# Four changes of order and operands in a two-layer transformer on one core: the context copy, one row of minima, layer 0's content products, and the tile that they read

**Profiler page.** The page is one execution under the profiler, slowest core; times in us unless marked ns, Lnnn a source line. Parts: engine busy times, 40 slices in busy tenths (PEclk is TensorE's granted clock), DMA queues, the critical chain, the costliest instruction groups (busy, mean ns, idle before and its releaser), DMA issues.

```text
span 2557.3 us, 44772 instructions
## 1 busy us (share of the span) xinstructions
PE 2170.4 (85%) x15656; PEld 1305.7 (51%) x15656; DVE 1775.3 (69%) x4849; ACT 1745.4 (68%) x3533; POOL 731.5 (29%) x731
## 2 busy tenths in 40 slices
PE   4588888888888989889898898888888888987987
PEld 1255545455454645456455564545645464544644
DVE  4486686767876677766777668676786767874493
ACT  4376677766777667766677676776676765874764
POOL 1100372014610246003540037201371024600372
PEclk8589999999989999899998999999998999998999
DMA  7763323444244341533326332344324344151010
GB/s 252 307 202 145 152 97 133 140 185 170 78 149 146 147 165 63 195 154 135 133 81 209 145 149 100 133 144 176 159 90 146 132 173 161 67 198 34 14 59 5
DMA packets 121808, 352.92 MB, mean 138 GB/s; under 512 B 11112, under 2 KB 21488, under 8 KB 104944
## 3 DMA queue, kind: packets, MB, share of 16 engines
q1 hardware_dynamic: 121584, 350.06, 36.7%
HBM read 146.07 MB, written 169.87 MB: 124 GB/s over the span
## 4 chain that ended last, share of the span: by engine, by line
PE 51%; ACT 19%; DVE 14%; issue 9%; POOL 1%; DMA 1%; SPq 0%; DVEq 0%; ACTq 0%; POOLq 0%
PE ps L1446 6%; PE ps L1620 5%; PE ps L1531 4%; PE ps L1533 4%; PE ps L1532 4%; PE ps L1459 4%; PE ps L1568 4%; ACT v L856 3%; DVE ps L1092 3%; ACT pt L928 3%; PE ps L1606 3%; PE ps L488 2%; PE ps L1631 2%; DVE pt L1204 2%; PE ps L533 2%
## 5 line engine op out<-in xcount | busy, mean ns | idle before, releaser
L856 ACT ACTIVATE v<-ps,mx 128x512 f32<-128x512 f32 x416 | 277.5, 691 | 96.0 <-DVE mx L1092 95.4
L1446 PE MATMUL ps<-k_ident,v 128*128 128x128 f32 x1664 | 251.1, 298 | 39.0 <-ACT v L856 14.1
L928 ACT ACTIVATE pt<-pt,mn 128x128 f32<-128x128 f32 (+3 forms) x512 | 279.6, 551 | 0.0
L1446 PEld LDWEIGHTS ps<-k_ident,v 128*128 128x128 f32 x1664 | 199.7, 152 | 150.8 <-ACT v L856 53.9
L813 POOL TENSOR_TENSOR pt<-pt 128x512 f16<-128x512 f32 x128 | 150.0, 1174 | 441.4 <-ACT pt L1009 441.4
L786 POOL TENSOR_SCALAR pt<-pt,inv 128x128 f32<-128x128 f32 (+1 forms) x256 | 199.0, 789 | 225.3 <-DVE inv L1213 225.3
L1092 DVE CUSTOM_DVE_ANT_0 ps<-ps,work 128x512 f32<-128x512 f32 x352 | 235.2, 713 | 32.7 <-PE ps L1432 32.7
L1204 DVE CUSTOM_DVE_ANT_0 pt<-ps,k_mask_s 128x128 f32<-128x128 f32 (+3 forms) x512 | 231.8, 482 | 31.5 <-PE ps L1568 28.4
L533 PE MATMUL ps<-pz,qv 128*128 128x128 f16 (+2 forms) x768 | 187.5, 271 | 53.3 <-ACT ext L548 16.1
L1606 PE MATMUL ps<-k_ident,pt 128*128 128x128 f32 x1280 | 213.4, 298 | 20.2 <-DVE ext L1226 14.3
L538 PE MATMUL ps<-pz,qv 128*128 128x128 f16 (+2 forms) x768 | 188.5, 270 | 42.3 <-ACT ext L548 11.6
(11 more groups left out here) (214 smaller groups left out, 5313.1 us busy)
## 6 DMA issues: line engine op xcount, KB each, us to landing
work<-spill SPq DMA_DIRECT2D x88, 1024.0 KB, 5.1
spill<-ext SPq DMA_DIRECT2D x64, 1280.0 KB, 4.7
spill<-v SPq DMA_DIRECT2D x32, 1280.0 KB, 4.8
spill<-work SPq DMA_DIRECT2D x32, 1280.0 KB, 4.5
ext<-spill SPq DMA_DIRECT2D x40, 1024.0 KB, 5.0
work<-work SPq DMA_DIRECT2D x256, 128.0 KB, 2.0
pt<-in_m_w SPq DMA_DIRECT2D x2, 2048.0 KB, 15.0
xin<-in_x SPq DMA_DIRECT2D x8, 256.0 KB, 2.8
```

The lines of the kernel that those rows point to most:

```text
L856: act.activation(score_rows(h)[:, i, :], bank((i + 2) % 4), ACT.Exp, bias=mx[:, h % 2, i, 0:1], scale=-1.0).then_inc(sem["a_exp_act"], 1)
L928: act.activation(p_, p_, ACT.Exp, bias=mn[:, h % 4, i:i + 1], scale=-1.0, accum_out=total[:, h % 4, i:i + 1]).then_inc(sem["c_exp_act"], 1)
L1446: last = pe.transpose(bank(4 + j % 2)[:, blk(i)], score_rows(h)[:, i, blk(j)], ident[:])
```

**Timings so far.**

- time, median of 3 runs: 2553.76 us (2550.97 to 2556.8)
- profiled execution, its time: 2559.09 us
- its span: 2557.3 us
- PE busy: 2170.4 us (85%)
- DVE busy: 1775.3 us (69%)
- ACT busy: 1745.4 us (68%)
- POOL busy: 731.5 us (29%)
- granted TensorE clock, mean: 0.94
- DMA: 352.92 MB, mean 138 GB/s

**Computes.**

```python
def layer0_attention(x):                      # H = 16, dh = 8
    q, k, v = heads(xn @ Wq + bq), heads(xn @ Wk + bk), heads(xn @ Wv + bv)
    p = (sinusoidal_pe(S, D) @ Wp).reshape(S, H, dh)
    content = einsum('bihd,bjhd->bhij', q + u_bias, k)
    pos = relative_shift(einsum('bihd,jhd->bhij', q + v_bias, p))
    return concat(softmax((content + pos) * dh**-0.5) @ v) @ Wo + bo
def layer0_ffn(x):                            # single-head attention, then 8 gated experts
    x = x + softmax(q @ k.T / sqrt(128)) @ v @ Wo + bo
    return x + sum(gates[e] * (relu(x @ W1[e] + b1[e]) @ W2[e] + b2[e]) for e in range(8))
def layer1_attention(x):                      # H = 16, dh = 64
    q, k = rope(heads(x @ Wq)), rope(heads(x @ Wk))
    return concat(softmax(causal(q @ k.T * scale)) @ heads(x @ Wv)) @ Wo + bo
def layer1_ffn(x):                            # one expert
    return (gelu(x @ W1 + b1) @ W2 + b2) * softmax(x @ Wr.T)[:, -1:]
```

**Patch.** ACT's context copy goes to the head of its turn. Round 5 of the rotated queries and keys goes ahead of the first scale, on ACT and POOL. In turn 15, DVE takes the four minima of the next batch's first row before the last turned copies of head 14. The content products read 128 rows: all four heads' queries against keys that are spread over the tile that held the positions, zero outside the head's 32 partitions. So that tile is filled twice per batch, by four DMAs each: with positions from DRAM behind the last content product, and with keys behind the last position product.

```diff
-        pz = sb("pz", [P, AH_, S + 4], F16)
+        spread = sb("spread", [P, AH_, S + 4], F16)
+        positions = nc.dram_tensor("positions", (P, G, S), F16).ap()
+        def spread_over(sp, src, done):
+
+            for q in range(HG):
+                sp.dma_start(spread[32 * q:32 * q + 32, q:AH_:HG, 1:S + 1], src[32 * q:32 * q + 32, :, :]).then_inc(done, 16)
...                                            # first block, SP
-                for q in range(HG):
-                    sp.dma_start(pz[32 * q:32 * q + 32, q:AH_:HG, 1:S + 1], compact[32 * q:32 * q + 32, :, :]
-                                 ).then_inc(positions_spread, 16)
+                spread_over(sp, compact, positions_spread)
+                sp.dma_start(positions, compact).then_inc(positions_kept, 16)
+                sp.wait_ge(positions_kept, 16)
...                                            # second block, SP
                 for h in range(AH_):
                     a_write(sp, 0, h, AHEAD)
+                sp.wait_ge(sem["a_pos_pe"], n(NU - 1))
+                spread_over(sp, ks, keys_spread)
...                                            # main block, SP
                     if b + 1 < B:
+                        sp.wait_ge(*after(b, "a_content_pe", 4 * AH_ - 1))
+                        spread_over(sp, positions, positions_spread)
                         for h in range(AH_ - 2):
                             a_write(sp, b, h, LETTERS)
                     for r in range(CH):
                         c_swap(sp, b, r)
                         if r in WRITTEN and b + 1 < B:
                             a_write(sp, b, WRITTEN[r], LETTERS)
+                        if r == 6 and b + 1 < B:
+                            sp.wait_ge(*after(b, "a_pos_pe", NU - 1))
+                            spread_over(sp, ks, keys_spread)
...                                            # POOL
                         r, h = s_ + 6, s_
+                        if h == 0:
+                            c_low(r - 1)
                         if h >= 0:
                             c_scale(h, 0)
                             c_scale(h, 1)
-                        if 0 <= r - 1 < CH:
+                        if h and 0 <= r - 1 < CH:
                             c_low(r - 1)
...                                            # ACT
                         r, e = s_ + 6, s_ + 1
+                        if s_ >= 5 and s_ % 2:
+                            c_context((s_ - 5) // 2)
                         if s_ >= 14 and s_ - 1 < CH:
                             c_turned(s_ - 1)
                         if 0 <= s_ < CH:
                             c_scale(s_)
-                        if 0 <= r - 1 < CH:
+                        if s_ and 0 <= r - 1 < CH:
                             c_round(r - 1)
...
-                        if s_ >= 5 and s_ % 2:
-                            c_context((s_ - 5) // 2)
                         if 0 <= s_ - 1 < 13:
                             c_turned(s_ - 1)
                         if 0 <= e < CH:
                             for i in range(NB):
                                 c_exp(e, i)
+                                if e == 0 and i == 3:
+                                    c_round(r)
...                                            # DVE
+                        if b + 1 < B and s_ == 15:
+                            for i in range(NB):
+                                a_min(b + 1, 0, i)
                         if 0 <= t < CH:
                             c_turned(t, 2)
                             c_turned(t, 3)
                         if b + 1 < B and s_ == 15:
-                            for h, i in ((0, 0), (0, 1), (0, 2), (0, 3), (1, 0), (1, 1)):
-                                a_min(b + 1, h, i)
+                            a_min(b + 1, 1, 0)
+                            a_min(b + 1, 1, 1)
...                                            # PE
+                    if name == FILLS[0][0]:
+                        pe.wait_ge(positions_spread, 16 * HG * (b + 2))
...
                 def a_content(b, h, i):
 
-                    q, g = quadrant(h), h // HG
+                    g = h // HG
+                    if h == 0 and i == 0:
+                        pe.wait_ge(keys_spread, 16 * HG * (b + 1))
...
-                    pe.matmul(bank((i + 2) % 4), qu[q, g, blk(i)], ks[q, g, :], start=True, stop=True
+                    pe.matmul(bank((i + 2) % 4), qu[:, g, blk(i)], spread[:, h, 1:S + 1], start=True, stop=True
                               ).then_inc(sem["a_content_pe"], 1)
```

More of the change, by code:

```diff
@@ L242, in build @@
         positions_spread = ctx.enter_context(nc.semaphore("positions_spread"))
+        positions_kept = ctx.enter_context(nc.semaphore("positions_kept"))
+        keys_spread = ctx.enter_context(nc.semaphore("keys_spread"))
         held = {name: sb("k_" + name, list(ap.shape), ap.dtype) for name, ap in ins.items()
@@ L342, in blk @@
             return slice(i * P, (i + 1) * P)
-        def quadrant(h):
-            return slice(32 * (h % HG), 32 * (h % HG) + 32)
         def every_token(name):
@@ L434, in _ @@
                 pool.wait_ge(setup_pool, 2)
-                pool.memset(pz[:], 0.0).then_inc(setup_pool, 1)
+                pool.memset(spread[:], 0.0).then_inc(setup_pool, 1)
                 first_rstd(pool, 0, 0)
@@ L532, in a_pos @@
                     m = 1 + (NB - 1 - i) * P + lo - left
-                    last = pe.matmul(dst[:, lo - w * S:hi - w * S], qv[:, g, blk(i)], pz[:, h, m:m + hi - lo],
+                    last = pe.matmul(dst[:, lo - w * S:hi - w * S], qv[:, g, blk(i)], spread[:, h, m:m + hi - lo],
                                      start=True, stop=True)
@@ L538, in a_pos @@
                     last = pe.matmul(dst[:, lo - w * S:hi - w * S], qv[:, g, i * P + 1:(i + 1) * P + 1],
-                                     pz[:, h, m:m + hi - lo], start=True, stop=True)
+                                     spread[:, h, m:m + hi - lo], start=True, stop=True)
             last.then_inc(sem["a_pos_pe"], 1)
```

**Estimate beforehand.** No single engine was taken to bound the kernel; PE came closest, with 51% of the chain. 2553.8 - 12 (context copy) - 16 (clock) + 4 (transfers at the start) = 2530 us, range 2500 to 2554.

**Outcome.** The edit saved 1.7% of the run time.

The changed kernel takes 2511.32 us (median of 4 runs, 2505.63 to 2513.84) against 2555.28 us of the kernel before on the same chip: ratio 0.9825, 95% interval 0.9801 to 0.985. It is 44 us faster.

The account below looks back on a forecast made before the run.

Parts of the forecast that it names:

- the first term: In layer 1, most of PE's 37.8 us of waits for ACT's context copy go; a third counted, about 12 us saved.
- The clock: In layer 0 attention, 128-row content products keep the granted clock up: 32 us over eight batches, half counted, 16 us saved.
- two windows of 7 us: In batch 2's layer 0 attention, clock 0.60 in 7 us with four 32-row content products, 1.00 in 7 us with none.
- Transfers: Nothing waits in steady state, save perhaps one key swap; at the start, kept copy and first key spread add 4 us.
- The row passed ahead: DVE takes the next batch's first row ahead of turned copies: 2.4 us of work traded within one wait, near nothing.
- The sum, 2530 us: Whole kernel: 2553.8 - 12 - 16 + 4 = 2530 us; chance of being faster 0.80, within 0.2% 0.10, slower 0.10.

**Why the time fell by 44 us, and what the prediction had right and wrong.**

**The main cause is the order of one copy on ACT.** In layer 1, PE may start the value products of a pair of heads only when ACT has copied the products of the pair before out of their PSUM bank. That copy stood behind a scale and a rounding in ACT's queue, though its input was mostly ready: in the kernel before ACT sat idle until its input came only 12 times of 64. PE waited for it 37.8 us in all, 48 times; with the copy at the head of its turn, 6.6 us, 8 times. Moving this copy alone in the kernel before took it from 2555.91 to 2522.06 us (ratio 0.987, 0.9851 to 0.9889), and putting it back alone in the changed kernel gave 2531.5 us where the whole change had 2511.32 (ratio 0.9911, 0.9888 to 0.9935, against 0.9825, 0.9801 to 0.985).

PE's timeline shows it turn by turn. The value products of the kernel before in the second half of a layer 1: start us, length us, engine, line, and in brackets the idle time before them and who ended it.

```profile
690.06 1.72 PE L1620 MATMUL ps<-ext,v 128*64 128x512 f32 x8 [1.09 <-ACT work L948]
...
699.38 1.72 PE L1620 MATMUL ps<-ext,v 128*64 128x512 f32 x8 [0.41 <-ACT work L948]
...
708.71 1.73 PE L1620 MATMUL ps<-ext,v 128*64 128x512 f32 x8 [0.64 <-ACT work L948]
...
717.38 1.73 PE L1620 MATMUL ps<-ext,v 128*64 128x512 f32 x8 [1.65 <-ACT work L948]
```

In the changed kernel only the last of the batch still waits:

```profile
717.45 1.73 PE L1642 MATMUL ps<-ext,v 128*64 128x512 f32 x8 [0.81 <-ACT work L961]
```

The starts of these products from pair to pair (us, taken from the traces of batches 1, 2 and 4) show which of the saved waits counted:

| gap between pairs | 2nd | 3rd | 4th | 5th | 6th | 7th |
|---|---|---|---|---|---|---|
| before | 10.4 | 10.4 | 9.3 | 9.3 | 8.7 | 11.5 to 13.5 |
| copy moved alone | 10.4 | 9.8 | 9.3 | 8.6 | 7.6 | 11.5 to 14.0 |
| changed kernel | 10.4 | 9.8 | 9.3 | 8.6 | 7.6 | 10.9 |
| changed, copy put back | 10.4 | 10.4 | 9.3 | 9.3 | 8.7 | 10.9 |
| changed, row put back | 10.4 | 9.8 | 9.3 | 8.6 | 7.6 | 11.7 to 13.4 |

The copy shortens three gaps, by 0.6, 0.7 and 1.1 us: 2.4 us a batch, 19 us over eight. At other pairs the wait went too, and the gap stayed: something else paces those turns. The last gap is the row's: it is 10.9 us with the copy put back, and longer with the row put back.

**Point by point.**

- *The context copy was forecast as the first term, at 12 us, a third of its 37.8 us of waits, since later waits on DVE would take the rest back.* The mechanism was right and the size was off: this is the most mis-sized term. It measured 20 us (put back alone) to 34 us (done alone). The gaps account for 19. A part of the difference goes with the clock, as an estimate from each kernel's median time and median granted clock: the copy done alone lost 16 us less to the clock than the kernel before (0.9475 against 0.942), and the changed kernel with the copy put back 7 us less than the changed kernel (0.957 against 0.954). Why the place of the copy should change the clock no run shows. DVE took little back: its own waits for PE's transposes fell as well, from 87.8 us in all to 41.3 us in the changed kernel, and 52.2 us with the copy moved alone, so a part of them had been the same delay handed on. A wait of the engine that holds half of the chain is not to be discounted by a flat fraction; the turns behind it say how much passes on.
- *The clock was forecast to rise if content products used 128 rows, for 16 us (half of 32).* The clock did rise. In layer 0, from the last add of the batch before to the last content product, summed over batches 1 to 6, 30.7 us were lost to the clock at 32 rows, both before and with only the rows taken back in the changed kernel, and 1.7 at 128 rows (lost is the sum of time times 1 minus the granted clock). What failed is the price. The 29 us of clock regained bought 7.6 us in these six stretches (386.1 to 378.5), a quarter and not half. In part the slower products fill time in which PE would wait for ACT and DVE: in 10.2 us of batch 2 PE was busy 9.12 us at half clock, and in the same place of the changed kernel 8.41 us at full clock, with ACT busy 9.24. But over all six stretches PE's idle time is the same, 47 us with 32 rows and 48 with 128, so the reason is not shown in full. The Trainium skill, "TensorE: Matmul & The Clock Gate", section "Terms", puts the penalty at the throttled time x (1 - K/N), K/N being the granted clock; an estimate by that rule is the same 29 us. The trace disagrees as far as the end is concerned. A quarter is not the price everywhere either: of two executions of the kernel before, one took 2546.2 us at a mean clock of 0.948 and one 2563.82 us at 0.937, by estimate 29 us more lost for 17.6 us more of time.
- *That the clock dips where the 32-row products are was read from two windows of 7 us, one with four of them at 0.60 and one without any at 1.00.* The same view has seven other windows with four to seven of these products and a clock of 1.00; two of them:

```profile
755.00:762.00 7.00, 1.38 (x7) 0.29 (x7) 1.00 0.53 179
790.00:797.00 7.00, 1.16 (x4) 0.28 (x4) 1.00 0.44 151
```

  The runs bear the guess out, but the two windows could not.
- *Transfers were forecast to cost 4 us once and nothing in the steady state.* The steady state was right: the spreads land in 3.4 us (median), the positions 7 us before the first position product, and neither PE nor the key swaps show a new wait of size. The start cost 8.3 us, with both barriers later, as forecast, but by twice as much. The kept copy of the positions lands 8.7 us after its issue, behind two weight loads, and the first barrier waits for it (about 5 us); the four issues of the first key spread take 4.4 us ahead of the read-backs that the second barrier waits for (about 3 us). No row stood behind the 4 us.
- *The row passed ahead was called near nothing, 2.4 us of DVE work traded within one wait.* In the trace these four minima take 2.7 us. Passed ahead, they shorten the last gap between pairs from 11.7 us or more to 10.9. With them put back the kernel took 2517.27 us, ratio 0.9847, which its interval (0.9824 to 0.9869) does not part from the whole.
- *Round 5 passed ahead of the first scale was not priced at all, and no reason was given.* Putting it back alone gave 2522.39 us, 0.9877 (0.9858 to 0.9895) against 0.9825 (0.9801 to 0.985), 11 us. The two orders beside the copy are worth 12.6 us together: 2522.06 us with the copy alone, 2509.5 with all three, on the same chip.
- *The sum, 2530 us,* came out 19 us too high: copy and round too small, clock too large, start too small. That it lies no further off is partly luck: the 16 us counted for the clock, of which the part on 128 rows left nothing, stand in for the 12.6 us of the two orders that were not counted.

**The part on 128 rows nets nothing that these runs can tell from zero.** The three changes of order without it gave 0.9817 (0.9798 to 0.9836), the whole change 0.9825 (0.9801 to 0.985). Its gain in layer 0 (7 us in six batches; from the first to the last content product 10 us over all eight) goes to the start, up to the first content product (8 us), and to the middle stage, from the attention's add on x to the bias add on x (5 us). The middle grows where its clock dips: in batches 1 to 6 it takes 91.4 to 91.5 us without a dip, whatever the kernel, and 91.8 to 93.5 us with one. Its instructions are the same; why the dips fall there is open (see below).

**What to carry to other kernels.**

When the busiest engine waits for a copy, look at when the copy's input was ready: if ACT did not idle for it, the fix is its place in the queue, and no work is added. Price the saved wait from the spacing of the turns behind it, gap by gap, not by a flat share. And price a higher clock by how long the same stretch takes at both clocks in the trace: here, where engines hand over to each other, three quarters of it did not reach the end of the stretch. A transfer that a start-up barrier waits for is to be priced behind the loads already queued, and its issues by what they push back in their own queue.

**What the runs showed of the hardware.**

At much the same busy share of PE the granted clock can be 1.00 or its lower level. With content products on 32 rows PE was busy 57.43 us of 64.90 and the clock was 0.89; on 128 rows, three quarters of them zero in the keys, it was busy 54.78 of 62.80 and the clock was 1.00. The kernel, its transfers and its order were the same. Just ahead of the first dip of that stretch PE did nearly the same in both: in 10 us at a clock of 1.00 it was busy 8.49 us with 64 products on 32 rows, and in the same place 8.70 us with 64 products on 128 rows. Then the clock fell to 0.50 for 10.2 us in the first and stayed at 1.00 in the second. Of the eight kernels traced, over six such stretches, all four with 128 rows lost 1.7 to 3.4 us to the clock; of the four with 32 rows three lost 29.0 to 30.7 us and one 17.1. The Trainium skill, "TensorE: Matmul & The Clock Gate", section "What's actually happening", says that the clock is set by how busy PE has been; these rows show that much the same busy share can have either clock.

A part of the lost clock came back elsewhere: with 128 rows the middle stage of all eight batches lost 19.5 us, with the rows alone put back to 32 8.5. In the middle stage a short dip to half clock can stand 30 to 34 us behind the attention's add. In batches 0 to 6 it stands in 19 of 28 cases in the four kernels with 128 rows, and in 4 of 28 in the four with 32 rows, though no instruction of that stage differs. In the first batch, a second dip stands about 90 us behind that add in all four kernels with 128 rows and in none with 32. The middle takes 726 to 731 us with 128 rows and 721 to 723 with 32. No run here tells why.
